# Down projection: 14 of 16 pairs of output tiles by seven block products in two passes over the contraction

### What does this kernel compute?

```python
x = L0_attn_x                                   # (2, 4096, 4096) float32
xn = _layernorm(x, axis=-1)

def _L0_attn_ref(x, w_gate, w_up, w_down):      # I = 11008
    s = silu(einsum('bsh,ih->bsi', x, w_gate))
    _, idx = top_k(-abs(s), I // 2)             # the I/2 smallest per token
    s = s with s[idx] = 0
    s = s * einsum('bsh,ih->bsi', x, w_up)
    return einsum('bsi,hi->bsh', s, w_down)     # "Down"

x = x + _L0_attn_ref(xn, ...) + _L0_ffn_ref(xn, ...)   # a dense base layer plus a small mixture of experts
```

### Which lines change?

Only tiles 0, 1, 16 and 17 are still computed plainly, in the stage that runs beside the masks. The other 28 tiles are 14 pairs (d, d + 16). Each pair goes by the seven products of two by two blocks: output tiles d and d + 16, contraction tiles k and k + 43, token halves. The seven moving operands of a contraction pair are four slices of `ph` (two overwritten in place) and three slices of a new tile `ex`, built by VectorE (`expand`). They don't fit for all 43 pairs, so there are two passes: 22 contraction pairs (`KA`), then 21 (`KB`), whose products are stored to HBM (`store_own` is new for 11 of them) and loaded into the same tiles between the passes. In pass one each output pair starts from z plus x (`plus_x`) and is stored to a new HBM tensor `q`; in pass two it starts from `q` and is stored to `y`. Recombination (`evict2`) is as before plus four additions. The weights' chunks hold 3 or 4 contraction pairs. In the diff `...` marks what is left out: tile addresses, semaphores, the body of `sums2` (it is `sums` with other buffers), the first part of `evict2`, which is that of `evict`, and the host's packing of the weights.

```diff
-ND = 32
-DIT = [(0, 4, k, min(4, IT - k)) for k in range(0, IT, 4)]
-for _o in range(4, ND):
...
+OT = (0, 1, NQ, NQ + 1)
+DIT = [(k, min(4, IT - k)) for k in range(0, IT, 4)]
...
+KA = list(range(NRM + 2, P_OWN))
+KB = list(range(NRM + 2)) + list(range(P_OWN, NP))
+D0 = 2
+NDP = NQ - D0
+NT = 2 * NDP
+DSUB = {22: (3, 3, 4, 4, 4, 4), 21: (3, 3, 3, 4, 4, 4)}
+DCH0, DCH = [], []
+for _t in range(NT):
+    DCH0.append(len(DCH))
+    _k = 0
+    for _n in DSUB[22 if _t < NDP else 21]:
+        DCH.append((_t, _k, _n))
+        _k += _n
+DCH0.append(len(DCH))
+DONE = {pr: (2 * i + 1) // 4 for i, pr in enumerate(DPAIRS)}
+A_CH = [n for n in range(DCH0[NDP - 1], DCH0[NDP]) for _ in range(DCH[n][2])]
...
+    NEX = 13
+    def mv2(i, p):
+        if p in (1, 6, 7):
+            j = {6: 0, 7: 1, 1: 2}[p]
+            return ex[i][:, 512 * j:512 * (j + 1)]
+        j = {2: 0, 3: 1, 4: 2, 5: 3}[p]
+        return ph[KA[i]][0][:, 512 * j:512 * (j + 1)]
...
+            def store_own(pr):
+                sync.dma_start(out=p_h[pr, :, :], in_=ph[pr][0][:, :]).then_inc(dPO, 16)
...
+                    store_own(P_OWN + j - 2)
...
+                    store_own(NP - 2)
+                    store_own(NP - 1)
+                if n in (4, 5):
+                    store_own(NRM + n - 4)
...
-            for o in range(ND):
...
+            for i, o in enumerate(OT):
+                if i == 2:
+                    sync.wait_ge(dPO, 16 * 11)
+                    sync.wait_ge(pDW, DONE[NP - 1] + 1)
+                sync.dma_start(out=zb[i][:, :], in_=z_h[o * 128:(o + 1) * 128, :]
+                               ).then_inc(dZL[i], 16)
+                if i >= 1:
+                    sync.wait_ge(vXA, i)
                 sync.dma_start(out=xr[:, :], in_=xt_h[o * 128:(o + 1) * 128, :]
                                ).then_inc(dXR, 16)
-            for o in range(ND - 2, ND):
-                sync.wait_ge(vY, o + 1)
-                sync.dma_start(out=y_h[o * 128:(o + 1) * 128, :], in_=zb[o % 2][:, :]
-                               ).then_inc(dY[o % 2], 16)
+            for i, o in enumerate(OT):
+                sync.wait_ge(vYE, 2 * i + 2)
+                sync.dma_start(out=y_h[o * 128:(o + 1) * 128, :], in_=zb[i][:, :]
+                               ).then_inc(dY[i], 16)
+            sync.wait_ge(pDW, NDI)
+            for t in range(NT):
+                d = D0 + t % NDP
+                rows = [slice((d + NQ * r) * 128, (d + NQ * r + 1) * 128) for r in range(2)]
+                for r in range(2):
+                    if t > 0:
+                        sync.wait_ge(vZF, 2 * t)
+                    if t >= NDP:
+                        sync.wait_ge(dQ[r], 16 * (t - 1))
+                    src = z_h if t < NDP else q_h
+                    sync.dma_start(out=zi[r][:, :], in_=src[rows[r], :]).then_inc(dZI[r], 16)
+                if t < NDP:
+                    for r in range(2):
+                        if 2 * t + r > 0:
+                            sync.wait_ge(vXP, 2 * t + r)
+                        sync.dma_start(out=xi[:, :], in_=xt_h[rows[r], :]).then_inc(dXI, 16)
+                if t == NDP - 1:
+                    sync.wait_ge(dPO, 16 * 11)
+                    for i, pr in enumerate(KB):
+                        sync.wait_ge(pCH, NCH + A_CH[i] + 1)
+                        if i >= 8:
+                            sync.wait_ge(vRA, len(KA) + i - 7)
+                        sync.dma_start(out=ph[KA[i]][0][:, :], in_=p_h[pr, :, :]
+                                       ).then_inc(dPB[i % 8], 16)
...
+            def store_q(t):
+                d = D0 + t % NDP
+                for r in range(2):
+                    ot = d + NQ * r
+                    gpsimd.wait_ge(vZF, 2 * t + 1 + r)
+                    gpsimd.dma_start(
+                        out=(q_h if t < NDP else y_h)[ot * 128:(ot + 1) * 128, :],
+                        in_=cof[r][:, :]).then_inc(dQ[r], 16)
+                t, k, nk = DCH[n]
+                if n < 3:
+                    gpsimd.wait_ge(pDW, (NDI - 3, NDI - 1, NDI)[n])
...
+                ).then_inc(dW2[n % 3], 16)
+                if n + 1 == DCH0[t + 1] and t > 0:
+                    store_q(t - 1)
+            store_q(NT - 1)
+            for r in range(2):
...
+            QB = NB + 8
+            for t in range(NT):
+                K = 22 if t < NDP else 21
+                for n in range(DCH0[t], DCH0[t + 1]):
+                    _, k0, nk = DCH[n]
+                    tensor.wait_ge(vT2, n + 1)
+                    if t == 0:
+                        tensor.wait_ge(vRA, k0 + nk)
+                    elif t == NDP:
+                        tensor.wait_ge(vRA, len(KA) + k0 + nk)
+                    for j, p in enumerate(PRODS):
+                        q = 7 * t + j
+                        bank = ps[(QB + q) % 8]
+                        if j == 2:
+                            release(pRW)
+                        if k0 == 0:
+                            if q < 8:
+                                tensor.wait_ge(vYE, q + 1)
+                            else:
+                                tensor.wait_ge(vE2, q - 8 + 1)
+                        for kk in range(nk):
+                            if p == 3:
+                                w = rw2[n % 3][:, (3 * nk + kk) * 128:(3 * nk + kk + 1) * 128]
+                            elif p == 4:
+                                w = rw2[n % 3][:, (2 * nk + kk) * 128:(2 * nk + kk + 1) * 128]
+                            else:
+                                b = {7: 0, 6: 1, 2: 2, 1: 3, 5: 4}[p] * nk + kk
+                                w = ts2[n % 2][:, b * 128:(b + 1) * 128]
+                            k = k0 + kk
+                            ins = mm(bank[:, :], w, mv2(k, p), k == 0, k == K - 1)
+                        if k0 + nk == K:
+                            ins.then_inc(pM, 1)
+                    release(pCH)
...
+            def expand(i, src):
+                V, E = ph[KA[i]][0], ex[i]
+                if src is not None:
+                    vector.wait_ge(dPB[i % 8], 16 * (i // 8 + 1))
+                    vector.wait_ge(pCH, NCH + A_CH[i] + 1)
+                di(vector.tensor_tensor(
+                    out=E[:, 0:1024].rearrange("p (r n) -> p r n", r=2),
+                    in0=V[:, :].rearrange("p (r n) -> p r n", r=2)[:, :, 0:512],
+                    in1=V[:, :].rearrange("p (r n) -> p r n", r=2)[:, :, 512:1024],
+                    op=OP.add))
+                di(vector.tensor_tensor(out=E[:, 1024:1536], in0=V[:, 0:512],
+                                        in1=V[:, 1536:2048], op=OP.add))
+                dw()
+                di(vector.tensor_tensor(out=V[:, 512:1024], in0=V[:, 512:1024],
+                                        in1=V[:, 1536:2048], op=OP.subtract))
+                di(vector.tensor_tensor(out=V[:, 1024:1536], in0=V[:, 1024:1536],
+                                        in1=V[:, 0:512], op=OP.subtract))
+                dw()
+                vector.engine_nop().then_inc(vRA, 1)
+            def sums2(n):
+                w = DCH[n][2] * 128
+                vector.wait_ge(dW2[n % 3], 16 * (n // 3 + 1))
+                if n >= 2:
+                    vector.wait_ge(pCH, NCH + n - 1)
+                R, T = rw2[n % 3], ts2[n % 2]
+                di(vector.tensor_tensor(out=T[:, 4 * w:5 * w], in0=R[:, 3 * w:4 * w],
+                                        in1=R[:, 0:w], op=OP.add))
+                di(vector.tensor_tensor(out=T[:, 2 * w:4 * w], in0=R[:, w:3 * w],
+                                        in1=R[:, 2 * w:4 * w], op=OP.add))
+                di(vector.tensor_tensor(out=T[:, 0:2 * w], in0=R[:, 0:2 * w],
+                                        in1=R[:, 2 * w:4 * w], op=OP.subtract))
+                dw()
+                vector.engine_nop().then_inc(vT2, 1)
+            def plus_x(t):
+                for r in range(2):
+                    vector.wait_ge(dZI[r], 16 * (t + 1))
+                    vector.wait_ge(dXI, 16 * (2 * t + r + 1))
+                    vector.tensor_tensor(out=zi[r][:, :], in0=zi[r][:, :], in1=xi[:, :],
+                                         op=OP.add).then_inc(vXP, 1)
+                vector.wait_ge(vXP, 2 * t + 2)
+            def evict2(t):
...
+                fin(0, 0, 7, s4)
+                vector.wait_ge(vE2, 7 * t + 5)
+                vector.wait_ge(pM, m0 + 7)
+                fin(1, 1, 6, s3)
+                vector.wait_ge(vC2, 4 * t + 4)
+                vector.engine_nop().then_inc(vE2, 2)
+                plus(0, 1, 1)
+                plus(0, 0, 3)
+                dw()
+                vector.engine_nop().then_inc(vZF, 1)
+                plus(1, 0, 2)
+                plus(1, 1, 4)
+                dw()
+                vector.engine_nop().then_inc(vZF, 1)
+            for i in range(4):
+                vector.wait_ge(dZL[i], 16)
+                vector.wait_ge(dXR, 16 * (i + 1))
```

(206 more changed lines are left out.)

### What does the profiler show before the change?

How to read it: one execution, slowest core, us unless ns; L and a number is a source line. 1 busy time by engine, 2 the same in 40 slices (tenths; PEclk the granted TensorE clock), 3 DMA queues, 4 the chain that set the end, 5 groups by cost and what they waited for, 6 DMA issues and landing times.

```text
span 3856.2 us, 47828 instructions; the slowest of 8 cores (3835.4 to 3856.2 us)
## 1 busy us (share of the span) xinstructions
PE 3750.0 (97%) x17720; PEld 1717.3 (45%) x17720; DVE 2068.9 (54%) x3099; ACT 1174.2 (30%) x812; POOL 370.0 (10%) x694
## 2 busy tenths in 40 slices
PE   5998999999999999999999999999799999999999
PEld 4453444444444444444444444444344444444444
DVE  5456777777775888868887555886710000000000
ACT  3110111111114989998999970000000000000000
POOL 1000000000001111111111111000000000000000
PEclk9999999999999999999999999999999999999999
DMA  9536877777767666766676667879876656566564
GB/s 235 96 65 131 161 136 131 131 131 131 131 132 179 131 141 130 153 138 137 109 139 129 119 109 135 173 168 224 246 185 124 119 116 127 109 125 117 118 126 86
DMA packets 185158, 532.52 MB, mean 138 GB/s; under 512 B 20704, under 2 KB 66272, under 8 KB 181728
## 3 DMA queue, kind: packets, MB, share of 16 engines
q0 software_dynamic: 99360, 357.72, 55.2%
q1 hardware_dynamic: 85568, 171.74, 13.0%
HBM read 733.97 MB, written 101.71 MB: 217 GB/s over the span
## 4 chain that ended last, share of the span: by engine, by line
PE 85%; DVE 7%; DMA 5%; issue 2%; DVEq 0%; ACT 0%; SPq 0%; ACTq 0%; POOLq 0%
PE q L622 85%; DMA ph<-u_scr 1%; DMA xb<-x 1%; DVE tmp L1209 1%; DVE tmp L1214 1%; DVE ph L1216 1%; DMA sl<-s_scr 1%; DMA raw<-wbF 1%; DVE tsm L1076 1%; DVE tsm L1074 1%; DVE lns L923 1%; DVE junkD L1157 0%; DVE tmp L1206 0%; DVE tsm L1072 0%; DMA raw<-wuF 0%
## 5 line engine op out<-in xcount | busy, mean ns | idle before, releaser
L622 PE MATMUL q<-xv,tsm 128*128 128x512 f16 x7760 | 1747.9, 379 | 0.6 <-DVEq L1145 0.4
L622 PE MATMUL q<-ph,raw 128*128 128x512 f16 x5504 | 1194.1, 380 | 24.6 <-DVE ph L1216 23.7
L622 PEld LDWEIGHTS q<-xv,tsm 128*128 128x128 f16 x7760 | 759.7, 98 | 918.8 <-issue 5.8
L884 ACT ACTIVATE junkA<-selA,mid 128x5504 int8<-128x5504 f16 x192 | 937.6, 4883 | 90.6 <-DMA selA<-a_scr 73.2
L622 PEld LDWEIGHTS q<-ph,raw 128*128 128x128 f16 x5504 | 538.9, 98 | 679.7 <-issue 35.2
L622 PE MATMUL q<-xv,raw 128*128 128x512 f16 x3104 | 738.2, 381 | 33.0 <-DVEq L1079 32.6
L1339 DVE TENSOR_TENSOR zb<-q,zb 128x512 f32<-128x512 f32 x64 | 41.2, 686 | 928.3 <-PE q L622 927.8
L622 PEld LDWEIGHTS q<-xv,raw 128*128 128x128 f16 x3104 | 302.8, 98 | 407.5 <-issue 49.9
L1072 DVE TENSOR_TENSOR tsm<-raw 128x512 f16<-128x512 f16 x388 | 165.0, 425 | 538.6 <-PE q L622 444.1
L873 ACT ACTIVATE sst<-cof 128x512 f16<-128x512 f32 x152 | 93.5, 631 | 849.2 <-DVE cof L1113 849.2
L1074 DVE TENSOR_TENSOR tsm<-raw 128x1024 f16<-128x1024 f16 x388 | 265.5, 684 | 0.0
(11 more groups left out here) (104 smaller groups left out, 1341.1 us busy)
## 6 DMA issues: line engine op xcount, KB each, us to landing
raw<-wuF POOLq DMA_DIRECT2D x172, 512.0 KB, 6.4
raw<-wsF POOLq DMA_DIRECT2D x152, 512.0 KB, 7.0
raw<-wdF POOLq DMA_DIRECT2D x112, 448.0 KB, 6.1
raw<-wbF POOLq DMA_DIRECT2D x64, 512.0 KB, 6.7
raw<-wdF POOLq DMA_DIRECT2D x56, 480.0 KB, 5.6
a_scr<-tb SPq DMA_DIRECT2D x40, 512.0 KB, 13.0
s_scr<-sst SPq DMA_DIRECT2D x38, 512.0 KB, 8.3
u_scr<-uo POOLq DMA_DIRECT2D x34, 512.0 KB, 7.3
```

Of the source, the lines that this page charges most:

```text
L622: ins = tensor.matmul(out, lhsT, rhs, start=start, stop=stop)
L884: ins = scalar.activation(out=junkA[:, :], in_=selA[:, p * HALF:(p + 1) * HALF], func=AT.Sign, bias=mid[:, t:t + 1], scale=-1.0, accum_out ...
```

### What were the times without the change?

| what | value |
|---|---|
| time, median of 3 runs | 3858.14 us (3855.1 to 3861.33) |
| profiled execution: its own time / span of its slowest core | 3857.74 / 3856.2 us |
| TensorE busy over the span | 3750.0 us (97%) |
| matmuls of Down (`q<-ph,raw`, 128 x 128 by 512 columns) | 5504, 1194.1 us busy |
| 2640 to 2814 us, about Down's first four tiles | TensorE 149.35 us busy (666 matmuls), VectorE 110.06, granted clock 0.97, DMA share 0.93 |
| 2814 to 3852 us, tiles 4 to 31 | TensorE 1037.88 us busy of 1038.00, VectorE 74.34, granted clock 1.00, DMA share 0.60 |
| TensorE's waits from 2500 us on | 23.7 us on masked operands (9 waits, longest 3.7 us), 1.3 on weight sums, 1.0 on a load |
| VectorE, one operation of 128 x 512 / x 1,024 float16, both from SBUF | 425 / 684 ns |
| the same, 128 x 512 float32 with one operand from PSUM / 128 x 1,024 float32 from SBUF | about 685 / 1225 ns |

### What was predicted before the run?

TensorE was taken as the bound after 2814 us. The terms -130 + 48 + 62 + 58 + 20 + 11 gave +69 us, so 3926 us, range 3862 to 3975, slower 0.84.

### Faster or slower?

The edit cost 3.7% of the run time.

The change made the kernel slower: 3999.93 us (median of 4 runs, 3992.28 to 4018.1) against 3858.97 us, a ratio of 1.0372 with a 95% interval of 1.0348 to 1.0395. That is 141 us, where 68 were forecast, and it lies above the stated range.

What follows compares the result with a forecast made beforehand.

Steps and rivals of the forecast that it cites:

- 602 matmuls fewer save 130 us: Down's later tiles, TensorE: 4,816 matmuls drop to 4,214 at 0.2157 us each, about 130 us off the path.
- The handover from Down's first four tiles to pass one: Four additions precede thirteen builds ending near 2852 us, TensorE done at 2814: 41 us idle, 7 more in first product group.
- Each boundary between pairs of output tiles: Four further additions and the sums outlast the 4.5 us chunk in hand: 2.3 us of wait, 27 times, 62 us.
- Holding VectorE for x: First pass: plus_x holds VectorE some 15 us against 10.5 us of chunks in hand: 4.5 us, 13 times, 58 us.
- 20 us at the change of passes, for 21 rebuilt operands: Between the passes: 21 operands rebuilt, 44 us of VectorE, half hidden, costing 20 us.
- 8 us for the lower clock behind all waits: TensorE after the gaps made by the change: lower clock there costs 8 us in all.
- The end behind the last matmul: The kernel's tail: 3 us added.
- The strongest case for a faster kernel: Loads land in 4 us, mostly hidden, boundaries cost 1 us; about 73 us lost against 130, 3801 us; faster given 0.13.

### Why the direction of the forecast was right and its size wrong

The change is slower because VectorE, working in its written order, delivers operands and weight sums late, and because behind many of TensorE's waits the matmuls run at half speed. The waits were forecast and came nearly as forecast; the slow matmuls behind them were put at 8 us and took 57. The means of the eight cores' profiled executions say how much. The plain matmuls of the 28 later tiles took 1038.8 us. Seven products instead of eight bring them to 908.9 us of work; measured were 36.7 us of handover, 596.7 us for pass one and 512.5 us for pass two, 1145.9 us. Of the 237 us lost, 180 are idle time (36.7, 89.5 and 54.0) and 57 are slow matmuls, busy time beyond 0.2157 us each (42 and 15). Of the 57, 48 are lower clock by the matmuls' starts; 9 are the way of the last matmul before each wait through the array (0.38 us instead of 0.2157).

- **602 matmuls fewer save 130 us: right.** In a run on another chip, with the recombination's four last additions moved behind the next weight sums and x left out, most pairs took 33.4 us in pass one and 31.7 us in pass two, which are 154 and 147 matmuls at the old 0.2157 us.
- **The handover from Down's first four tiles to pass one costs 41 us idle and 7 more in the first pair: right.** 36.7 us, and on the slowest core 9.3 us in the first pair (4.4 idle, the rest slow matmuls). There the four additions of x ended at 2836.3 us, thirteen builds of 2.1 us at 2863.4, and TensorE, done at 2830.3, began again at 2866.0. The forecast's own two times, 2852 and 2814 us, leave 38 us; the first sums and eviction, 2.6 us here, make up the rest, which it did not name.
- **Each boundary between pairs of output tiles costs 2.3 us: right.** 2.6 us in pass two, 2.5 in most pairs of pass one. Moving the four additions behind the next sums took the wait away there, and pass two fell from 512.5 to 470.8 us.
- **Holding VectorE for x costs a second wait of 4.5 us a pair in pass one: right on the average, wrong in its shape.** On the slowest core the average was 4.4 us, but most second waits were of 2 to 4 us and two of 9 to 10. Without x, and with the additions moved, pass one fell from 596.7 to 484.8 us.
- **20 us at the change of passes, for 21 rebuilt operands: about right.** The first pair of pass two took 57.3 us on the slowest core where its neighbours took 34.5, and the last of pass one took 43.3.
- All waits together were put at 188 us and came to 180.
- **8 us for the lower clock behind all waits: this is the step that failed; slow matmuls took 57 us, 48 of them by the clock alone.** The cause was tested in the kernel before: when TensorE was only made to wait 55 times in Down, 173.0 us in all, 95.0 us of slow matmuls came on top (86 by the clock alone), at a granted clock of 0.92, with nothing else of the change in it.
- **Smaller misses.** The end behind the last matmul went from 4.3 to 12.0 us (7.7 us more, 3 forecast): eviction, four additions and two stores follow each other. Down's first four tiles took 6.2 us more (none forecast). Down began 4.5 us later, ahead of nearly all that was changed; no run says why. All this makes 125.5 us for the mean core; the slowest core lost 140.4, as the cores spread from 20.8 us to 49.2. The slowest one began Down 14.6 us after the mean core (10.1 before) and took 10.3 us longer in pass one, where the cores differ most; no run says why it was this one.

The price of a wait could have been read before the change. TensorE in Down's first four tiles, on the slowest core of the kernel before (stretch, its length, TensorE's busy us):

```profile
2633.10:2813.00 179.90, 155.25 (x693) 68.06 (x692) 115.47 (x109) 0.00 (x0) 12.14 (x23) 0.97 0.93 243
```

That is 24.6 us of idle time, and 155.25 us for 688 matmuls worth 148.4: 6.9 us of slow matmuls, 0.28 us for each us of waiting. On the 188 us of waits forecast that is 53 us, and the sum would have been +114 us instead of +69.

The strongest case for a faster kernel, loads landing in 4 us and boundaries of 1 us (3801 us), did not come true: x landed in 6.1 us by the median in pass one. A version with x left out of those tiles and the four additions moved took 0.9917 of the time of the kernel before.

In pass one the waits couldn't be taken away singly. With only the boundary's four additions moved, pass one grew from 596.7 to 683.8 us, since the loads of z and x start later, TensorE comes to the next chunk earlier, and the load of x takes longer there. With only the additions of x moved it fell to 546.5 us, with both to 542.0 (528 to 560 over the cores, so hardly different), where VectorE stood 171 us for x on the slowest core. What slows x's load, the stores of q beside it or the weights, was not separated.

On the clock the Trainium skill, "TensorE: Matmul & The Clock Gate", Part 1, says that the array's throttled state is the default, at 1.2 GHz, and that activity releases it to 2.4 GHz. The traces agree: in one pair of tiles of pass one the granted clock was 0.52 in the 3.2 us behind a wait of 2.9 us and 1.00 in the 7.9 us after them.

### What carries over to other kernels?

When a change swaps TensorE's work for waits, price every wait twice: its own length, and the slow matmuls behind it, by the ratio that a stretch with waits in the same profile shows (here 0.28 to 0.55 us of slow matmuls for each us, where most waits were of 2.5 to 3 us; 0.24 in pass one with only the boundary's additions moved, where most were of 10 to 16 us). An engine that works in order and also waits for loads must not stand ahead of the operands of the next chunk; count what it does between two chunks against the chunk's length. Before one of two waits is taken away, ask what else starts later or meets other transfers.

### What did the runs show of the hardware?

- Waits of nearly the same length don't cost the same (slow matmuls: what they took from start to start beyond 0.2157 us, up to the next wait; all cores). In the kernel before with waits put in, 216 waits of 2.66 us were followed by 1.00 us of slow matmuls in the mean: 88 by none, the other 128 by 1.4 to 1.7 us. Another 216 of 3.0 to 3.2 us were followed by 2.11 us in the mean, 94% of them by more than 0.5 us. In pass two of the change, 70 of 95 waits of 2.6 to 2.7 us cost nothing and 25 about 1.7 us; in pass one with x's additions moved, all 96 waits of 2.4 to 2.5 us cost 1.7 us each. So the price of one wait isn't fixed by its length alone.
- A wait of 10 to 16 us cost little more than one of 3: in 111 of 114 cases 1.3 to 3.3 us of slow matmuls, 2.4 in the mean.
- A load of x of 512 KB took 6.1 us by the median in pass one, 8.0 us with both sets of additions moved; once VectorE waited 13.2 us for one that went out beside the stores of q and a weight load.
